# Ternary weights of the second FFN: quantised on VectorE in their final layout instead of transposed as signs on TensorE

**Profile.** The page is one execution under the profiler, slowest core; times in us unless marked ns, Lnnn a source line. Parts: engine busy times, 40 slices in busy tenths (PEclk is TensorE's granted clock), DMA queues, the critical chain, the costliest instruction groups (busy, mean ns, idle before and its releaser), DMA issues. The chain is left out here.

```text
span 100.3 us, 2076 instructions
## 1 busy us (share of the span) xinstructions
PE 90.5 (90%) x646; PEld 82.0 (82%) x646; DVE 86.4 (86%) x203; ACT 78.0 (78%) x138; POOL 66.3 (66%) x90
## 2 busy tenths in 40 slices
PE   3896899969989999999799999999899999899970
PEld 2694699958678888888688888889799999799960
DVE  3389999999999999999999999999999978892230
ACT  3579994998986589999667499997988799966420
POOL 4077779989983895078968987999981966005400
PEclk9999999999999999999999999999999999999997
DMA  0999995000000000000000000000000022000006
GB/s 21 323 351 371 422 410 208 0 3 0 3 0 0 0 3 7 0 0 0 0 3 7 0 0 0 0 0 0 0 0 7 32 72 102 2 0 10 0 0 209
DMA packets 4018, 6.43 MB, mean 64 GB/s; under 512 B 424, under 2 KB 3496, under 8 KB 3752
## 3 DMA queue, kind: packets, MB, share of 16 engines
q1 hardware_dynamic: 3856, 6.29, 17.1%
q10 hardware_dynamic: 152, 0.02, 0.1%
HBM read 5.26 MB, written 1.05 MB: 63 GB/s over the span
## 5 line engine op out<-in xcount | busy, mean ns | idle before, releaser
L294 POOL TENSOR_TENSOR h_lo<-h,h_hi 128x512 fp32r<-128x512 f32 x9 | 12.3, 1369 | 12.2 <-DVE h_hi L302 7.0
L763 DVE TENSOR_TENSOR_SCAN run<-bank,kv 128x256 f32<-128x256 f32 x32 | 19.9, 672 | 0.0
L1167 PE MATMUL bank<-xin_hi,w1T 128*128 128x256 f32 x64 | 16.2, 290 | 0.8 <-DVE xin_lo L288 0.4
L1201 PE MATMUL bank<-w2T,h_hi 128*128 128x256 f32 x64 | 16.1, 288 | 0.0
L1099 PE MATMUL bank<-num,AT 128*128 128x256 f32 x64 | 15.5, 385 | 0.5 <-DVE hm L869 0.5
L1167 PE MATMUL bank<-xin_lo,w1T 128*128 128x256 f32 x64 | 15.7, 282 | 0.0
L585 ACT ACTIVATE h<-bank,vec 128x256 f32<-128x256 f32 x32 | 13.3, 477 | 3.0 <-PE bank L1167 2.7
L1201 PE MATMUL bank<-w2T,h_lo 128*128 128x256 f32 x64 | 15.6, 282 | 0.0
L1115 PE MATMUL bank<-hm,BT 128*128 128x256 f32 x64 | 14.6, 382 | 0.1
L1167 PEld LDWEIGHTS bank<-xin_hi,w1T 128*128 128x128 f32 x64 | 12.1, 190 | 1.7 <-DVE xin_lo L288 0.6
L1115 PEld LDWEIGHTS bank<-hm,BT 128*128 128x128 f32 x64 | 11.9, 190 | 1.7 <-DVE hm L869 0.2
(11 more groups left out here) (129 smaller groups left out, 210.1 us busy)
## 6 DMA issues: line engine op xcount, KB each, us to landing
w_nat<-in_w_dram SPq DMA_DIRECT2D x2, 1024.0 KB, 9.0
F_nat<-in_fside_BxSxS_dram SPq DMA_DIRECT2D x4, 256.0 KB, 4.0
x_nat<-in_x_dram SPq DMA_DIRECT2D x4, 256.0 KB, 5.4
out_dram<-outb SPq DMA_DIRECT2D x3, 256.0 KB, 2.2
AT<-in_A_dram SPq DMA_DIRECT2D x1, 512.0 KB, 10.7
BT<-in_Bw_dram SPq DMA_DIRECT2D x1, 512.0 KB, 11.4
out_dram<-outb SPq DMA_DIRECT2D x2, 128.0 KB, 2.1
vec<-in_vectors_dram ACTq DMA_DIRECT2D x1, 17.0 KB, 3.2
```

What stands on the lines that cost most here:

```text
L294: eng.tensor_tensor(h_lo[:, b % 2, 2 * j:2 * j + 2], h32[:, b % 2, 2 * j:2 * j + 2], h_hi[:, b % 2, 2 * j:2 * j + 2].bitcast(F32), ALU.sub ...
L763: dve.tensor_tensor_scan(run[:, r, c, q], decay_ps[:, l, c, b:b + 1].broadcast_to([P, T]), kv[:, b, c, q], 0.0, ALU.mult, ALU.add).then_in ...
L1167: mm = pe.matmul(bank[g_bank[g]][:, (f % 2) * T:(f % 2 + 1) * T], w1T[:, c, f * P:(f + 1) * P], part[:, b % 2, c], start=(c == 0 and part ...
L1201: mm = pe.matmul(o_region(b, n), part[:, b % 2, f, n * P:(n + 1) * P], w2T[:, f], start=False, stop=(f == NF - 1 and part is h_lo and (n = ...
```

**Starting point.**

- three runs, median (lowest to highest): 102.22 us (101.94 to 102.27)
- span of the profiled execution: 100.3 us
- TensorE matmul busy: 90.5 us (90%)
- VectorE busy: 86.4 us (86%)
- ScalarE busy: 78.0 us (78%)
- GpSimd busy: 66.3 us (66%)
- chain that ended last: TensorE 18%, VectorE 9%, ScalarE 9%, waiting for nothing shown 3%

**Computes.**

```python
def absmean_quant(w):
    scale = jnp.mean(jnp.abs(w))
    mask = (jnp.abs(w) >= scale * 0.7).astype(w.dtype)
    return jnp.sign(w) * mask
w1_q = absmean_quant(w1)                       # w1 [1024, 256]
w2_q = absmean_quant(w2)                       # w2 [256, 1024]
h = jnp.einsum('bsd,fd->bsf', x, w1_q) + b1
h = jax.nn.gelu(h, approximate=False)
out = jnp.einsum('bsf,df->bsd', h, w2_q) + b2
...
x = x + _L0_ffn_ref(_L0_cond_ref(x, F, F, w, u, cond), A, Bw, Wg)
x = x + _L1_ffn_ref(_L1_cond_ref(x, F, F, w, u, cond), w1, b1, w2, b2)
```

**Patch.** The host lays both weights out with the FFN's contracted channel on the partitions, so no transposition is left. ScalarE still sums absolute values, but keeps them (w1's in one half of h32, w2's in the other), and writes plain signs in bf16. VectorE forms (|w| >= t) * sign(w) in four instructions of 128x1024 elements straight into w1T and w2T, at four places of its order. The first two gelu batches, which overwrite h32, wait for them. The transposes, the evacuations and the bf16 identity are gone, and so is one of the two threshold instructions.

```diff
-            def flat_w(k):
-                return (w1_nat if k == 0 else w2_nat)[:, :, :].rearrange(flat)
-
             def abs_sum(k):
                 act.wait_ge(w_loaded[k], 16)
                 if k:
                     act.wait_ge(wsum_ready, k)
 
-                act.activation(h32[:, 0].rearrange("p f t -> p (f t)"), flat_w(k), ACT.Abs, accum_out=wsum[:, k:k + 1]).then_inc(wsum_ready, 1)
-
-            def sign_above(k):
-
-                act.wait_ge(thr_ready, 2)
-                act.activation((above1 if k == 0 else above2)[:, :, :].rearrange(flat), flat_w(k), ACT.Sign,
-                               bias=thr[:, 1, k:k + 1]).then_inc(above_ready, 1)
-
-            def sign_below(k):
-                act.wait_ge(thr_ready, 2)
-                if k:
-                    act.wait_ge(qT_psum, 4)
-                act.activation(below[:, :], flat_w(k), ACT.Sign, bias=thr[:, 0, k:k + 1]).then_inc(below_ready, 1)
-
-            def evacuate_wT(k):
-                act.wait_ge(qT_psum, k + 1)
-                if k < 4:
-                    dst = w1T[:, k // 2, 4 * P * (k % 2):4 * P * (k % 2 + 1)]
-                else:
-                    dst = w2T[:, 2 * (k - 4):2 * (k - 4) + 2].rearrange("p f d -> p (f d)")
-                act.activation(dst, bank[WT_BANK][:, :], ACT.Sign).then_inc(wT_ready, 1)
+                act.activation(h32[:, k].rearrange("p f t -> p (f t)"), w_nat[:, k], ACT.Abs, accum_out=wsum[:, k:k + 1]).then_inc(wsum_ready, 1)
+
+            def signs(k):
+                act.wait_ge(w_loaded[k], 16)
+                act.activation(w_sign[:, k], w_nat[:, k], ACT.Sign).then_inc(w_sign_ready, 1)
...
                 if b >= 2:
                     act.wait_ge(hlo_ready[j], b - 1)
+                else:
+                    for half in range(2):
+                        act.wait_ge(wT_ready[2 * b + half], 1)
...
             gate_exp(0)
-            sign_below(0)
-            sign_above(0)
+            signs(0)
             copy_mask(0)
-            evacuate_wT(0)
-            sign_above(1)
+            signs(1)
             log_den(0, 2)
             reciprocal(0, 2)
             gate_exp(1)
-            evacuate_wT(1)
             keep_x1(0)
-            evacuate_wT(2)
             copy_mask(1)
             act.preload_act_table_set("gelu_and_others")
             tanh(0)
             act.preload_act_table_set("natural_log_exp_and_others")
             log_den(0, 3)
-            sign_below(1)
             gate_exp(2)
-            evacuate_wT(3)
             reciprocal(0, 3)
             keep_x1(1)
             act.preload_act_table_set("gelu_and_others")
             tanh(1)
-            evacuate_wT(4)
             copy_mask(2)
             act.preload_act_table_set("natural_log_exp_and_others")
             log_den(1, 0)
-            evacuate_wT(5)
             reciprocal(1, 0)
-            evacuate_wT(6)
             gate_exp(3)
             xin_high(act, 0)
             keep_x1(2)
-            evacuate_wT(7)
...
             def thresholds():
                 dve.wait_ge(wtot_psum, 1)
-                dve.tensor_scalar(thr[:, 0], bank[WT_BANK][:, 0:2], 1.0 / (DFF * C), 0.7, ALU.mult, ALU.mult).then_inc(thr_ready, 1)
+                dve.tensor_scalar(bank[DVE_BANK][:, THR_AT:THR_AT + 2], bank[WT_BANK][:, 0:2], 1.0 / (DFF * C), 0.7, ALU.mult, ALU.mult).then_inc(thr_ready, 1)
+
+            def quantise(k, half):
                 dve.wait_ge(thr_ready, 1)
-                dve.tensor_scalar(thr[:, 1], thr[:, 0], -1.0, None, ALU.mult).then_inc(thr_ready, 1)
+                dve.wait_ge(w_sign_ready, k + 1)
+                if k == 0:
+                    part = [t.rearrange("p (c f) -> p c f", c=NC)[:, :, half * DFF // 2:(half + 1) * DFF // 2]
+                            for t in (h32[:, 0].rearrange("p f t -> p (f t)"), w_sign[:, 0])]
+                    into = w1T[:, :, half * DFF // 2:(half + 1) * DFF // 2]
+                else:
+                    part = [h32[:, 1, half * NF // 2:(half + 1) * NF // 2].rearrange("p f t -> p (f t)"), w_sign[:, 1, half * DFF:(half + 1) * DFF]]
+                    into = w2T[:, half * NF // 2:(half + 1) * NF // 2].rearrange("p f d -> p (f d)")
+                dve.scalar_tensor_tensor(into, part[0], bank[DVE_BANK][:, THR_AT + k:THR_AT + k + 1], part[1],
+                                         ALU.is_ge, ALU.mult).then_inc(wT_ready[2 * k + half], 1)
...
             select_expert(1, 1)
             select_expert(1, 0)
+            quantise(0, 0)
...
             select_expert(2, 1)
+            quantise(0, 1)
...
             own_keys(1, 2)
+            quantise(1, 0)
...
             xin_high(dve, 1)
+            quantise(1, 1)
...
-            def transpose_weights(k):
-                pe.wait_ge(above_ready, k // 4 + 1)
-                pe.wait_ge(below_ready, k // 4 + 1)
-                pe.wait_ge(identb_ready, 1)
-                if k:
-                    pe.wait_ge(wT_ready, k)
-                for s in range(4):
-                    if k < 4:
-                        f, c = 4 * (k % 2) + s, k // 2
-                        at, above = f * C + c * P, above1
-                    else:
-                        f, c = 2 * (k - 4) + s // 2, s % 2
-                        at, above = c * DFF + f * P, above2
-                    into = bank[WT_BANK][:, s * P:(s + 1) * P]
-                    pe.matmul(into, above[:, :, :].rearrange(flat)[:, at:at + P], identb[:, :], start=True, stop=False)
-                    mm = pe.matmul(into, below[:, at:at + P], identb[:, :], start=False, stop=True)
-                mm.then_inc(qT_psum, 1)
...
                 if b == 0:
-                    pe.wait_ge(wT_ready, 4)
+                    pe.wait_ge(wT_ready[j // 2], 1)
...
                 pe.wait_ge(hlo_ready[j], b + 1)
-                pe.wait_ge(wT_ready, 8)
+                if b == 0:
+                    pe.wait_ge(wT_ready[2 + j // 2], 1)
...
             fill(4)
-            transpose_weights(0)
             gate_logits(1)
-            transpose_weights(1)
             expert_in(1, 1)
             expert_out(0)
-            transpose_weights(2)
             transpose_mask(1)
             expert_in(1, 0)
             place_residual(1)
-            transpose_weights(3)
             gate_logits(2)
             expert_out(1)
             expert_in(2, 0)
-            transpose_weights(4)
             expert_in(2, 1)
             transpose_mask(2)
-            transpose_weights(5)
             place_residual(2)
             gate_logits(3)
             expert_in(3, 0)
-            transpose_weights(6)
             expert_out(2)
-            transpose_weights(7)
...
+    def by_channel(a):
+        n, rows = a.shape
+        return a.T.reshape(rows // P, P, n).transpose(1, 0, 2).reshape(P, -1)
+
     return {
         'x': x, 'fside_BxSxS_0': inputs['fside_BxSxS_0'], 'cond_512': inputs['cond_512'],
         'vectors': np.concatenate(vectors, axis=1),
 
         'A': A.reshape(P, NM, NC, P).transpose(3, 2, 1, 0).reshape(P, NC * NM * P),
         'Bw': Bw.transpose(0, 2, 1).reshape(P, NM * C),
-        'w1': w1.reshape(-1, P, C).transpose(1, 0, 2).reshape(P, -1),
-        'w2': w2.reshape(NC, P, -1).transpose(1, 0, 2).reshape(P, -1),
+        'w1': by_channel(inputs['L1_ffn_w1']),
+        'w2': by_channel(inputs['L1_ffn_w2']),
```

More of the change, by code:

```diff
@@ L62, in adaln_ffn_kernel @@
         ident = sb("ident", [P, P])
-        identb = sb("identb", [P, P], BF16)
         expert_of = sb("expert_of", [P, P])
@@ L96, in adaln_ffn_kernel @@
         w2T = sb("w2T", [P, NF, C], F32R)
-        above1 = sb("above1", [P, NF, C], BF16)
-        above2 = sb("above2", [P, NC, DFF], BF16)
+        w_nat = sb("w_nat", [P, 2, 2 * DFF])
+        w_sign = sb("w_sign", [P, 2, 2 * DFF], BF16)
         wsum = sb("wsum", [P, 2])
-        thr = sb("thr", [P, 2, 2])
         logits = sb("logits", [P, NI, NE])
@@ L119, in adaln_ffn_kernel @@
         ones = sb("ones", [P, P], F32, early)
-        w1_nat = sb("w1_nat", [P, NF, C], F32, early)
-        w2_nat = sb("w2_nat", [P, NC, DFF], F32, early)
-        below = sb("below", [P, 2 * DFF], BF16, early)
         F_nat = sb("F_nat", [P, NB, NT, C], F32, early)
@@ L133, in adaln_ffn_kernel @@
         w_loaded = per("w_loaded", 2)
-        consts_ready, identb_ready = sem("consts_ready"), sem("identb_ready")
+        consts_ready = sem("consts_ready")
         FT_psum, xT_psum = sem("FT_psum"), sem("xT_psum")
@@ L153, in adaln_ffn_kernel @@
         wsum_ready, wtot_psum, thr_ready = sem("wsum_ready"), sem("wtot_psum"), sem("thr_ready")
-        below_ready, above_ready = sem("below_ready"), sem("above_ready")
-        qT_psum, wT_ready = sem("qT_psum"), sem("wT_ready")
+        w_sign_ready, wT_ready = sem("w_sign_ready"), per("wT_ready", 4)
         logits_psum, logits_ready = sem("logits_psum"), sem("logits_ready")
@@ L176, in adaln_ffn_kernel @@
         ND = LAYERS * NC * NB
-        NEG_AT, IDX_AT, GREC_AT, EXPERT_AT = 4 * ND, 4 * ND + 2, 4 * ND + 2 + NI, P
```

(16 more changed lines are left out.)

**Outcome.** Run time went up by 5.4%.

The changed kernel takes 107.64 us (four runs, 107.51 to 108.31) against 102.25 us in the same session; the ratio is 1.0541 with a 95% interval of 1.0496 to 1.0586. It is slower by 5.4 us, more than the forecast 106.2 and outside its range. The profiled execution took 107.66 us with a span of 105.9 us, 5.6 us more than the span before.

The account below looks back on a forecast made before the run. VectorE was taken to bound the kernel from 26 to 70 us. Four instructions at 4.7 us, less 0.65 idle time and 0.17 for a threshold instruction, leave about 4: 102.2 + 4.0 = 106.2 us, range 104.6 to 107.2.

Parts of the forecast that it names:

- VectorE sets the pace, and the removed work was off the path: From 26 to 70 us VectorE, busy 43.35 of 44.00 us, bounds; TensorE's savings lie in time it spends waiting.
- The delay reaches the end nearly whole: After TensorE takes the gelu's bank at 72.02 us, nothing gets shorter, so about 4.0 us of delay reaches the end.
- Four instructions cost about 4.7 us: Four added 128x1024 quantising instructions on VectorE, 1.1 to 1.3 us each, cost 4.4 to 5.2, say 4.7 us.
- 0.65 us of VectorE's idle time would come back: Better-fed waits on VectorE may return 0.65 us of idle time, taken off the added cost.
- the threshold instruction: One tiny threshold instruction fewer on VectorE, a saving of 0.17 us.
- The rival that TensorE's lower clock carries the excess: Raised after the result, no chance given: TensorE's half clock without transposes, 50 to 58 us, carries the loss beyond 4 us.

**Why the prediction was wrong in size.**

The main cause of the 5.4 us is work added to the engine that sets the pace. The change adds four quantising instructions to VectorE, which was busy for 43.35 of 44.00 us from 26 to 70 us, and they push its fixed order back by 5.74 us. Two runs show it from both sides: the change without these four took 101.91 us (0.9969 of the kernel before), and the kernel before with four one-SBUF-input instructions of the same size and nothing else took 106.89 us (1.0472).

- VectorE sets the pace, and the removed work was off the path: right. With the transposes, evacuations and half of the signs gone and nothing added to VectorE, the kernel gained only 0.4 us, of which about 0.3 us is the lead that VectorE has already at 22.9 us, one threshold instruction less among it.
- The delay reaches the end nearly whole: right. VectorE's order was 5.84 us late at 72.1 us and 5.75 us late at its last copies.
- Four instructions cost about 4.7 us: wrong, and this is the step that failed, the largest of the terms that were off (1.04 us). The price of one undisturbed was right, 1.20 us from start to start against an estimate of 1.1 to 1.3. But the forecast took its price from instructions of which one input lies in PSUM; the new ones read two tensors from SBUF. When GpSimd was reading SBUF, the one that came second stood still: the fourth took 2.06 in place of 1.28 us, and the four together cost 5.74 in place of 4.80 us. With the second input read from PSUM instead, at the same places, all four took 1.28 us and pushed the order back by 4.80 us, and the GpSimd instructions beside them fell from 2.25 and 2.27 us to 1.28 and 1.29.
- 0.65 us of VectorE's idle time would come back: wrong. Without the four instructions and with ScalarE 6.7 us less busy in that stretch, VectorE was still idle for 0.66 us. The largest part of it, 0.3 us, stands ahead of the expert masks, where no other engine is named as releaser; better-fed neighbours don't help there.
- Not in the forecast: a wait for the gate's logits at 29.9 us, which moved VectorE's order by 0.37 us, while TensorE ran at half clock from 23 to 26 us. The run of the old kernel with four instructions added had it too (0.22 us, at half clock from 24 us), with every transpose in place; the change without its four instructions, with every transpose gone, kept the full clock and had no such wait. So the missing transposes alone don't bring it. In all six traces the wait and the half clock there come together; that the clock causes it is likely, but wasn't tested.

The sum closes: the forecast was 4.7 less 0.65 less 0.17, or 3.9 us. Add 1.04 for the four, 0.65 for the idle time that didn't return and 0.37 for the logits, take off 0.1 for the head start and 0.03 for the threshold instruction, and 5.8 us stand there, the lateness that the trace shows at 72 us. This is the one profiled pair; the medians of the timed runs differ by 5.4 us. Other executions of the kernel before were granted a lower clock too, so the 0.37 us need not be part of that difference.

The rival that TensorE's lower clock carries the excess has fallen for the longer of its two stretches. Dummy transposes in the old places brought the granted clock from 50 to 58 us back from 0.57 to 1.00, and the kernel took 107.50 us in place of 107.64. The lower clock from 23 to 26 us was still there; by the sum it can carry at most the 0.37 us.

**What to carry to other kernels.**

Before work is moved, ask which engine has no idle time at the place: here 7 us taken from an engine that waits were worth 0.4 us at most, and what was given to the packed one was paid nearly in full. Price a new VectorE instruction by where its inputs lie, not by size alone: if two come from SBUF, look at what GpSimd does at that moment. A stretched duration among equals, 2.06 beside 1.28 us, is a wait in disguise, which the list of waits doesn't have. Idle time without another engine as releaser was no reserve here.

**What the runs showed of the hardware.**

The lower clock came and went between executions. From 22 to 26 us TensorE's order is the same in the kernel before and in that kernel with four VectorE instructions added; the profiled run of the first was granted 1.00 there, that of the second 0.66. In the changed kernel it was 0.50 from 23 to 26 us, the level of 1.2 GHz. From 18 to 22 us TensorE had been busy 3.03 us in the changed kernel, 3.16 in the one with a single SBUF input, whose clock fell too, and 3.17 in the kernel before, which kept its clock. The price was small. Four executions of the changed kernel with clocks of 0.952, 0.984, 0.984 and 0.984 over the span took 105.9, 105.8, 105.4 and 105.5 us. Of the kernel before, six executions at 0.983 and six at 0.995 or more both have a median span of 100.5 us. What decides it in one execution and not in another wasn't tested.
